# Folding two LayerNorms' gains and offsets into weights, choosing both samples' experts at once, and summing tokens while scaling

## The chip, the cores and the metric

One Trainium2 chip, one core. The metric is the device time of the whole program in microseconds (us), median over runs of the same kernel; each profile is one execution of it, with the program's names for tiles and the line numbers of the kernel.

## What is computed

64 samples pass through a patch tokenizer (8 x 8 patches of 3 x 28 x 28, a class token, 65 tokens), are joined with 128 text tokens (193 tokens of width 128), go through a Mamba block with attention and a feed-forward part, and at last through a mixture of experts that chooses one of 16 experts per sample. All is float32. Cut to what the change touches:

```python
# LN0 (no gain) -> Mamba m; then, with x the normalized input:
h1 = _ln(m + x, ln1_g, ln1_b)                      # ln1_g: "g1", ln1_b: "e1"
qkv = h1 @ mha_in_w.T + mha_in_b                   # 8 heads of 16
attn = softmax(q k / 4) v @ mha_out_w.T + mha_out_b
h2 = _ln(attn + h1, ln2_g, ln2_b)                  # "g2", "e2"
ff = gelu(h2 @ w1.T + b1) @ w2.T + b2
h = h + _ln(ff + h2, ln3_g, ln3_b)                 # "g3", "e3"
x = _layernorm(h)                                  # LN4, no gain
scores = softmax(mean(x, tokens) @ Wg + bg); idx = argmax(scores)
out = h + scores[idx] * (x @ We[idx] + be[idx])
```

## The kernel before, in words

Activations stand transposed, the 128 features on the partitions and the tokens along the row. Two samples make a pair of W = 386 columns, and the 32 pairs go through a software pipeline. Its stages are K (loads and tokenizer), F (LN0, input projection, step sizes `dt`), C (the state scan, in 8 chunks 0 to 7 of 4 states x 386 columns), A and B (LN1 and attention), E (LN2, feed-forward, LN3, LN4, experts; steps E2, E3, E4 are the LayerNorms).

The order of the work is written out by hand in the tuple `ORDER` (L75): 148 steps with a lag each. In iteration i, `program` issues step (name, lag) for pair i - lag, and every engine takes from the tuple, in this order, the steps that it owns. Engines are in order, so a step that waits holds all that stands behind it on its engine. Waits are semaphores, set by hand.

A chunk c of stage C is three VectorE instructions of 1544 columns: `C drv c` (L947, `dtu` times B), `C scan c` (L962, the recurrence), `C hc c` (L974, times C). TensorE adds the four states of the chunk into PSUM bank `yp` with identity matmuls (`C sum c`), and a slot of `hst` is free again after that. ScalarE makes the decays of a chunk (`C dec c`, L462). After chunk 7, `C g` (L980) multiplies the sum by the gate, and `C out` projects it.

The steps that the change touches. `A nrm` (`h1_out`) scales LN1: product with `g1` and the inverse root, two instructions of a Newton step, and an addition of `e1`. `E2 nrm` (`h2_out`) scales LN2 into `cen` and applies `g2` and `e2` with a second instruction. `E4 xm` (`xm_out`) scales LN4; `E msum` (`pool_tokens`) sums its tokens; `E lg` makes the logits on one partition; `E top` (`top`) takes the maximum and its index, for the samples one after the other; `E gate` makes the gate value and `E gbm` spreads it over 128 partitions on TensorE. GpSimd reads the indices and loads the experts' weights (`E wsel`). Ahead of the pipeline a preparation centers weights and makes biases (L830 to L881); the pipeline of ScalarE and TensorE waits for its end, `prep_done`.

Of the kernel before, what the change touches and what calls it, by code (L numbers as in the profile page):

```python
# [1169 lines left out]
```

## Time and profile before

| | |
|---|---|
| median of 3 runs | 2639.42 us (2634.63 to 2639.96) |
| the profiled execution, its own time | 2637.26 us |
| its span, first to last instruction | 2635.4 us |
| VectorE (DVE) busy | 2403.1 us, 91% |
| TensorE (PE) matmul busy | 2331.3 us, 88% |
| ScalarE (ACT) busy | 1649.4 us, 63% |
| GpSimd (POOL) busy | 122.0 us, 5% |
| mean granted TensorE clock | 0.956 |

Busy shares are averages over three parts: a start in which the pipeline fills, some thirty rounds that look alike, and an end in which stage C has no pair left. An instruction's duration overlaps that of its follower on VectorE by some 0.08 us, so the cost of an instruction in a row of them is the distance from its start to the next start.

### The profile page before, as it was taken

The page shows a single profiled execution, that of the slowest core. Times are in us where ns is not written, and L with a number is a line of the kernel's source. Part 1 is how long each engine was busy: PE and PEld are TensorE (multiplying, and loading weights), DVE is VectorE, ACT ScalarE, POOL GpSimd, SP SyncE. Part 2 cuts the span into 40 slices and gives each one's busy share as a digit, 9 for nine tenths or more (in the row PEclk, how much of TensorE's full clock was granted, in tenths as well). Part 3 has the DMA queues.
Part 4 walks back from the last instruction along what each step waited for, and adds up shares of the span by engine and source line. Part 5 has one row for each costly group of instructions (what it writes and reads, how often), then busy time and mean ns, then how long its engine had stood idle before and what let it go on. Part 6 is the DMA issues. An engine that isn't in the chain of part 4 may idle for free.

```text
span 2635.4 us, 34766 instructions
## 1 busy us (share of the span) xinstructions
PE 2331.3 (88%) x13210; PEld 1374.3 (52%) x13210; DVE 2403.1 (91%) x2155; ACT 1649.4 (63%) x2758; POOL 122.0 (5%) x164
## 2 busy tenths in 40 slices
PE   5789999999999999999999999999999999999775
PEld 3445555555555555555555555555555555555442
DVE  2999999999999999999999999999999999999931
ACT  2456666666766666676666676666666666666532
POOL 0000000000000000000000000000000000000000
PEclk9899999999999999999999999999999999999986
DMA  4323333232332332333323233332223333322200
GB/s 148 123 82 124 105 128 105 102 124 84 127 105 104 115 116 102 106 118 113 105 102 124 84 127 105 128 105 102 110 98 117 114 105 111 120 99 87 83 9 10
DMA packets 69113, 274.98 MB, mean 104 GB/s; under 512 B 8539, under 2 KB 30948, under 8 KB 65252
## 3 DMA queue, kind: packets, MB, share of 16 engines
q1 hardware_dynamic: 66900, 268.55, 28.8%
q0 software_dynamic: 2048, 4.23, 0.6%
q8 instruction: 104, 1.70, 0.3%
q14 instruction: 61, 0.50, 0.1%
HBM read 258.52 MB, written 14.23 MB: 103 GB/s over the span
## 4 chain that ended last, share of the span: by engine, by line
DVE 49%; PE 33%; issue 9%; ACT 8%; DMA 0%; SPq 0%; DVEq 0%; POOLq 0%; POOL 0%; ACTq 0%
DVE hst L962 20%; PE yp L572 13%; PE fe L572 12%; PE ap L572 8%; DVE hst L974 8%; DVE hst L947 7%; DVE negm L996 5%; DVE cen L829 3%; ACT dec L462 2%; ACT pT L489 2%; DVE dtu L829 2%; ACT sq L395 1%; DVE x L829 1%; ACT sq L388 1%; ACT dtu L441 1%
## 5 line engine op out<-in xcount | busy, mean ns | idle before, releaser
L962 DVE TENSOR_TENSOR_SCAN hst<-dec,hst 128x1544 f32<-128x1544 f32 x256 | 858.8, 3365 | 0.0
L572 PE MATMUL yp<-hst,ident_s 128*128 128x386 f32 x2048 | 759.0, 515 | 11.5 <-DVE hst L974 11.5
L462 ACT ACTIVATE dec<-dt,a_neg 128x384 f32<-128x384 f32 x1024 | 541.6, 604 | 92.8 <-DVE hst L962 88.7
L572 PEld LDWEIGHTS yp<-hst,ident_s 128*128 128x128 f32 x2048 | 390.2, 198 | 301.6 <-issue 75.2
L974 DVE TENSOR_TENSOR hst<-hst,bc_rep 128x1544 f32<-128x1544 f32 x256 | 449.8, 1757 | 0.0
L947 DVE TENSOR_TENSOR hst<-dtu,bc_rep 128x1544 f32<-128x1544 f32 x256 | 443.9, 1755 | 2.2 <-PE yp L572 1.5
L489 ACT ACTIVATE pT<-ap 128x1544 f32<-128x1544 f32 (+1 forms) x128 | 186.2, 1455 | 317.5 <-PE ap L572 316.8
L996 DVE TENSOR_REDUCE negm<-ap 128x8 f32<-128x1544 f32 (+1 forms) x128 | 224.0, 1750 | 17.7 <-PE ap L572 17.7
L572 PE MATMUL fe<-x,tap_s 128*128 128x386 f32 x512 | 174.9, 495 | 7.3 <-DVE x L829 7.3
L572 PE MATMUL ap<-kT,qT 32*128 32x193 f32 (+1 forms) x2048 | 125.2, 361 | 56.6 <-ACT rden L505 48.9
L572 PEld LDWEIGHTS fe<-x_t,tokw_s 112*128 112x128 f32 x1344 | 161.1, 196 | 17.8 <-issue 9.1
L572 PE MATMUL fe<-x_t,tokw_s 112*128 112x128 f32 x1344 | 167.1, 282 | 2.0 <-ACT dt L432 1.7
L572 PEld LDWEIGHTS ap<-kT,qT 32*128 32x128 f32 (+1 forms) x2048 | 79.6, 169 | 119.4 <-ACT rden L505 73.5
L572 PEld LDWEIGHTS fe<-x,tap_s 128*128 128x128 f32 x512 | 97.7, 191 | 79.7 <-DVE x L829 9.1
L572 PE MATMUL ap<-qT,kT 32*128 32x193 f32 (+1 forms) x2048 | 119.6, 348 | 17.6 <-DVE qT L1005 14.3
L572 PE MATMUL fe<-h,w_s 128*128 128x386 f32 x256 | 100.3, 516 | 38.1 <-ACT zs L417 28.8
L343 POOL TENSOR_TENSOR oT<-o_sb,rden 128x386 f32<-128x386 f32 x32 | 44.6, 1392 | 1904.1 <-ACT rden L507 1904.1
L541 ACT ACT_TABLE_LOAD x99 | 127.0, 1283 | 1.8
L572 PE MATMUL ap<-pT,v_s 128*32 128x193 f32 (+1 forms) x2048 | 98.6, 332 | 15.4 <-ACT pT L489 15.4
L572 PE MATMUL fe<-sq,mean_w 128*128 128x386 f32 x192 | 89.7, 552 | 23.5 <-ACT sq L388 23.5
L572 PEld LDWEIGHTS ap<-qT,kT 32*128 32x128 f32 (+1 forms) x2048 | 75.8, 162 | 65.5 <-DVE qT L1005 35.8
L572 PEld LDWEIGHTS ap<-pT,v_s 128*32 128x32 f32 (+1 forms) x2048 | 60.5, 110 | 65.9 <-ACT pT L489 35.3
(146 smaller groups left out, 2846.3 us busy)
## 6 DMA issues: line engine op xcount, KB each, us to landing
bc_rep<-bc_scratch SPq DMA_DIRECT2D x256, 772.0 KB, 5.2
x_t<-in_xh SPq DMA_DIRECT2D x32, 1176.0 KB, 9.2
h_scratch<-h_new SPq DMA_DIRECT2D x32, 193.0 KB, 5.7
h_res<-h_scratch SPq DMA_DIRECT2D x32, 193.0 KB, 2.6
out<-outb SPq DMA_DIRECT2D x32, 193.0 KB, 6.0
wsel<-in_wexp POOLq DMA_DIRECT2D x64, 64.5 KB, 2.1
h_new<-in_txt SPq DMA_DIRECT2D x32, 128.0 KB, 2.5
bc_scratch<-xd SPq DMA_DIRECT2D x32, 48.2 KB, 1.6
```

Source lines behind the costliest of these rows:

```text
L343: pool.tensor_tensor(oT[:, :, 0, :], o_sb[:, :, :], rden[:, :, :], ALU.mult).then_inc(s["o0_done"], 1)
L388: A(sq_t[:, :], cen_ps, ACT.Square, bias=bias).then_inc(s[f"ln{k}_sq"], 1)
L395: A(rstd_t[:, :], var_ps, ACT.Ln, bias=eps_s[:, :]).then_inc(s[f"ln{k}_lnv"], 1)
L462: last = A(dec[:, slot, j, :, 1:T], src, ACT.Exp, scale=a_neg[:, k:k + 1])
L489: A(pT[0:n, t, :, :].rearrange("p (g e) q -> p g (e q)", g=4), ap[0:n, :, 0:W], ACT.Exp).then_inc(s["p_done"], 1)
L541: act.preload_act_table_set(want)
L572: return pe.matmul(out_ps, lhsT, rhs, start=first, stop=last)
L829: return V.scalar_tensor_tensor(out=out_, in0=in0, scalar=scalar, in1=in1, op0=op0, op1=op1)
L947: V.tensor_tensor(hst[:, c % SLOTS, :, :], dtu[:, par, half:half + 1, :].to_broadcast([128, NG, W]), bc_rep[:, g % 2, 0, :, :], ALU.mult). ...
L962: V.tensor_tensor_scan(x, dec[:, slot, :, :, :].rearrange("p j b t -> p (j b t)"), x, 0.0, ALU.mult, ALU.add).then_inc(s["scan_done"], 1)
L974: V.tensor_tensor(x, x, bc_rep[:, g % 2, 1, :, :], ALU.mult).then_inc(s["hc_done"], 1)
L996: V.tensor_reduce(negm[0:n, t, :, :, HD].rearrange("p e g -> p g e"), ap[0:n, :, 0:W].rearrange("p g (e k) -> p g e k", e=GRP), AX.X, ALU. ...
```

## The change

LN1 and LN2 no longer apply gain and offset. `g1` is multiplied into the query, key and value weights and into a new matrix `res1_s` (the centering matrix times `g1`) that adds the residual; `g2` in the same way into `w1_s` and `res2_s`. The offsets `e1` and `e2` go into the biases. This is done once, in the preparation, on TensorE and VectorE. `E4 xm` is one instruction per sample with an accumulator output, and `E msum` is gone. The logits of both samples stand on two partitions, so `E top` handles both at once; `gate` is made as a 2 x 128 tile by a reciprocal of a broadcast operand and turned into `gate_b` by a matmul with a 2 x 2 identity. `ORDER` is written anew. The diff, cut to its core:

```diff
+    ("E store", 5), ("F bc 0", 1), ("F sp_l", 1), ("E wsel", 4), ("C sum 5", 2), ("E gbc", 4), ("F dts", 1),
+    ("K mm0", 0), ("A qaug1", 3), ("F dtu", 1), ("A st10", 3), ("C hc 6", 2), ("K mm1", 0), ("A pr10", 3),
+    ("C scan 7", 2), ("E y2", 4), ("A st11", 3), ("K mm2", 0), ("A pr11", 3), ("C drv 0", 1), ("C sum 6", 2),
+    ("C dec 0", 1), ("K x", 0), ("E gbias", 4), ("C hc 7", 2), ("C dec 1", 1), ("A pv1", 3), ("C scan 0", 1),
+    ("C sum 7", 2), ("E outa", 4), ("B o_ev1", 3), ("B sel1", 3), ("K pos", 0), ("E out", 4), ("C g", 2),
+    ("F hstore", 0), ("F bc 1", 1), ("F mean", 0), ("B rd1", 3), ("C drv 1", 1), ("C out", 2), ("F sq", 0),
...
+    ("E hres", 3), ("K txt", -1), ("C dec 3", 1), ("E2 nrm", 3), ("C drv 3", 1), ("A qk", 2), ("C scan 2", 1),
+    ("F u", 0), ("A qk_ev", 2), ("F in_z", 0), ("A v", 2), ("C scan 3", 1), ("F zs", 0), ("C sum 1", 1),
+    ("A v_ev", 2), ("E f1a", 3), ("C hc 2", 1), ("A s00", 2), ("C drv 4", 1), ("E ga", 3), ("A max00", 2),
...
@@ TensorE, preparation @@
+            mm(ap[0:1, 1, 0:D], col("e1"), vw_s[:, :]).then_inc(s["vrow_mm"], 1)
+            for g in range(2 * GRP):
+                mm(ap[:, 0, 3 + g:4 + g], qkw_s[:, g, :], col("e1"))
+            for j in range(FC):
+                last = mm(ap[:, 0, 7 + j:8 + j], w1_s[:, j, :], col("e2"))
+            pe.wait_ge(s["vrow_done"], 1)
+            for g in range(GRP):
+                last = mm(ap[:, 1, g:g + 1], vrow[:, g, :, :].rearrange("p a b -> p (a b)"), unit_s[0:1, :])
+            last.then_inc(s["vrow_mm"], 1)
+            pe.wait_ge(s["bv_done"], 1)
             for g in range(GRP):
                 mm(ap[:, 0, 0:1], ow_s[:, g, :], col("bv", g), g == 0, False)
+            mm(ap[:, 0, 0:1], center_w[:, :], col("e1"), False, False)
...
+            mm(ap[:, 0, 1:2], center_w[:, :], col("e2"), True, False)
...
             pe.wait_ge(s["prep_done"], 1)
+            pe.wait_ge(s["folded"], 8)
@@ TensorE, pipeline @@
-                mm(ap[:, 0, 0:W], center_w[:, :], h1[:, par, :], True, False)
+                mm(ap[:, 0, 0:W], res1_s[:, :], h1[:, par, :], True, False)
-                mm(fe[:, 0, 0:W], center_w[:, :], h2[:, :], True, False)
+                mm(fe[:, 0, 0:W], res2_s[:, :], h2[:, :], True, False)
-                for b in range(PAIR):
-                    last = mm(fe[0:1, 0, b * E:b * E + E], msum[:, b:b + 1], wg_s[:, :])
+                mm(fe[0:PAIR, 0, 0:E], msum[:, :], wg_s[:, :]).then_inc(s["lg_mm"], 1)
-                mm(fe[:, 0, W:W + PAIR], ones_s[:, :], gate[:, :]).then_inc(s["gb_mm"], 1)
+                mm(fe[:, 0, W:W + PAIR], gate[:, :], ident_s[0:PAIR, 0:PAIR]).then_inc(s["gb_mm"], 1)
@@ VectorE, preparation @@
+            V.tensor_copy(vrow[:, :, :, 0:HD], ap[0:1, 1, 0:D].rearrange("p (g a b) -> p g a b", g=GRP, a=4)
+                          ).then_inc(s["vrow_done"], 1)
+            V.wait_ge(s["vrow_mm"], 2)
+            V.tensor_tensor(col("bv", 0, GRP), col("bv", 0, GRP), ap[:, 1, 0:GRP], ALU.add).then_inc(s["bv_done"], 1)
             V.wait_ge(s["bias_mm"], 1)
+            stt(col("bq", 0, GRP), ap[:, 0, 3:3 + GRP], HD ** -0.5, col("bq", 0, GRP), ALU.mult, ALU.add
+                ).then_inc(s["folded"], 1)
+            V.tensor_tensor(col("bk", 0, GRP), ap[:, 0, 3 + GRP:3 + 2 * GRP], col("bk", 0, GRP), ALU.add
+                            ).then_inc(s["folded"], 1)
+            V.tensor_tensor(col("b1", 0, FC), ap[:, 0, 7:7 + FC], col("b1", 0, FC), ALU.add).then_inc(s["folded"], 1)
+            for w, g in ((qkw_s[:, :, :].rearrange("p a b -> p (a b)"), "g1"), (vw_s[:, :], "g1"),
+                         (w1_s[:, :, :].rearrange("p a b -> p (a b)"), "g2")):
+                V.tensor_scalar(w, w, col(g), None, ALU.mult).then_inc(s["folded"], 1)
+            V.tensor_scalar(res1_s[:, :], center_w[:, :], col("g1"), None, ALU.mult).then_inc(s["folded"], 1)
+            V.tensor_scalar(res2_s[:, :], center_w[:, :], col("g2"), None, ALU.mult).then_inc(s["folded"], 1)
@@ VectorE, pipeline @@
-                stt(cen1[:, :], ap[:, 3, 0:W], col("g1"), rstd1[:, :], ALU.mult, ALU.mult).then_inc(s["ln1_nrm"], 1)
-                newton(1, a, h1[:, par, :], ap[:, 2, 0:W], cen1[:, :], cen1[:, :]).then_inc(s["h1_scaled"], 1)
-                V.wait_ge(s["h1_scaled"], a + 1)
-                V.tensor_scalar(h1[:, par, :], cen1[:, :], col("e1"), None, ALU.add).then_inc(s["ln1_out"], 1)
+                stt(cen1[:, :], ap[:, 3, 0:W], -0.5, rstd1[:, :], ALU.mult, ALU.mult).then_inc(s["ln1_nrm"], 1)
+                newton(1, a, h1[:, par, :], ap[:, 2, 0:W], cen1[:, :], h1[:, par, :]).then_inc(s["ln1_out"], 1)
-                stt(cen[:, :], ap[:, 0, 0:W], bo_c, sq2[:, :], ALU.add, ALU.mult).then_inc(s["ln2_nrm"], 1)
-                V.tensor_scalar(h2[:, :], cen[:, :], col("g2"), col("e2"), ALU.mult, ALU.add).then_inc(s["ln2_out"], 1)
+                stt(h2[:, :], ap[:, 0, 0:W], bo_c, sq2[:, :], ALU.add, ALU.mult).then_inc(s["ln2_out"], 1)
-                stt(xm[:, :, :].rearrange(flat), fe[:, 0, 0:W], e3_c, sq4[:, :], ALU.add, ALU.mult
-                    ).then_inc(s["ln4_out"], 1)
-                V.tensor_reduce(msum[:, :], xm[:, :, :], AX.X, ALU.add).then_inc(s["msum_done"], 1)
+                for b in range(PAIR):
+                    last = V.scalar_tensor_tensor(out=xm[:, b, :], in0=fe[:, 0, b * T:b * T + T], scalar=e3_c,
+                                                  in1=sq4[:, b * T:b * T + T], op0=ALU.add, op1=ALU.mult,
+                                                  accum_out=msum[:, b:b + 1])
-                for b in range(PAIR):
-                    V.max(top8[:, b, :], lg[:, b, :]).then_inc(s["top_done"], 1)
-                for b in range(PAIR):
-                    V.tensor_scalar(lgm[:, b, :], lg[:, b, :], top8[:, b, 0:1], None,
-                                    ALU.subtract).then_inc(s["lgm_done"], 1)
-                    V.max_index(idx8[:, b, :], top8[:, b, :], lg[:, b, :]).then_inc(s["idx_done"], 1)
+                V.max(top8[:, :], lg[:, :]).then_inc(s["top_done"], 1)
+                V.tensor_scalar(lgm[:, :], lg[:, :], top8[:, 0:1], None, ALU.subtract).then_inc(s["lgm_done"], 1)
+                V.max_index(idx8[:, :], top8[:, :], lg[:, :]).then_inc(s["idx_done"], 1)
-                V.reciprocal(gate[:, :], den2[:, :]).then_inc(s["gate_done"], 1)
+                V.reciprocal(gate[:, :], den2[:, :].to_broadcast([PAIR, 128])).then_inc(s["gate_done"], 1)
```

What the new `ORDER` moves, engine by engine: on VectorE `C g` stood behind `C hc 7`, `C drv 0`, `C drv 1` and now stands behind `C hc 7`, `C scan 0`, `K pos`; on TensorE `A pv1` stood behind `C sum 7` and now stands ahead of it, `E f1a` stood ahead of `A qk` and now stands behind `A v`; on SyncE `F bc 1` stood first behind the chunk it waits for and now stands behind `K x` and `F hstore`. The lags between the stages, seen from stage C, stay as they were, but for steps that cross the border of a round.

## Rows read from the trace of the kernel before

**Rows 1.** The page's first part: busy time, share of the span, instructions.

```profile
PE 2331.3 (88%) x13210; PEld 1374.3 (52%) x13210; DVE 2403.1 (91%) x2155; ACT 1649.4 (63%) x2758; POOL 122.0 (5%) x164
```

**Rows 2.** The instructions of one line, `C g`: first and last start.

```profile
L980 DVE TENSOR_TENSOR ypd<-yp,zs x32: 956/962/964, 126.7 to 2521.9; 128x772 f32<-128x772 f32 x32
```

**Rows 3.** Busy by stretch, two rounds; columns PE, PEld, DVE, ACT, POOL, clock, DMA.

```profile
1032.10:1108.20 76.10, 69.62 (x420) 41.48 (x416) 74.64 (x67) 51.30 (x87) 3.67 (x5) 1.00 0.32 112
...
1263.70:1342.80 79.10, 73.28 (x416) 42.87 (x412) 74.70 (x67) 51.29 (x87) 3.67 (x5) 0.94 0.33 114
```

**Rows 4.** The same view, ten microseconds inside a longer round.

```profile
1180.00:1190.00 10.00, 8.18 (x28) 4.27 (x28) 7.53 (x8) 7.59 (x13) 1.35 (x1) 0.53 0.42 158
```

**Rows 5.** Timeline of VectorE at `A nrm` and `E2 nrm`: start, duration.

```profile
1072.17 0.56 DVE L829 SCALAR_TENSOR_TENSOR cen<-h,cen 128x386 f32<-128x386 f32 x1
1072.77 0.42 DVE L989 TENSOR_SCALAR h<-cen,colt 128x386 f32<-128x386 f32 x1
1073.10 1.76 DVE L947 TENSOR_TENSOR hst<-dtu,bc_rep 128x1544 f32<-128x1544 f32 x1
1074.78 0.61 DVE L829 SCALAR_TENSOR_TENSOR cen<-ap,bias_c,sq 128x386 f32<-128x386 f32 x1
1075.43 0.48 DVE L1018 TENSOR_SCALAR h<-cen,colt 128x386 f32<-128x386 f32 x1
1075.83 1.76 DVE L974 TENSOR_TENSOR hst<-hst,bc_rep 128x1544 f32<-128x1544 f32 x1
```

**Rows 6.** The same timeline from `E4 xm` to the end of `E top`.

```profile
1030.31 0.62 DVE L829 SCALAR_TENSOR_TENSOR xm<-fe,bias_c,sq 128x386 f32<-128x386 f32 x1 [0.37 <-ACT sq L397]
1030.84 1.76 DVE L947 TENSOR_TENSOR hst<-dtu,bc_rep 128x1544 f32<-128x1544 f32 x1
1032.52 0.55 DVE L1038 TENSOR_REDUCE msum<-xm 128x2 f32<-128x386 f32 x1
1032.98 1.76 DVE L996 TENSOR_REDUCE negm<-ap 128x8 f32<-128x1544 f32 x1
...
1035.52 0.17 DVE L829 SCALAR_TENSOR_TENSOR lg<-fe,bg_s 1x32 f32<-1x32 f32 x1
...
1036.31 0.20 DVE L1053 TENSOR_SCALAR lgm<-lg,top 1x16 f32<-1x16 f32 x1
...
1036.59 1.74 DVE L996 TENSOR_REDUCE negm<-ap 65x8 f32<-65x1544 f32 x1
```

**Rows 7.** Groups of VectorE by shape: busy us, mean ns, idle before.

```profile
L829 DVE SCALAR_TENSOR_TENSOR cen<-ap,colt,sq 128x386 f32<-128x386 f32 x32 | 19.7, 615 | 7.5 <-ACT sq L397 7.5
L829 DVE SCALAR_TENSOR_TENSOR cen<-fe,sq 128x386 f32<-128x386 f32 x32 | 17.3, 539 | 3.8 <-ACT sq L397 3.8
L829 DVE SCALAR_TENSOR_TENSOR h_new<-fe,colt 128x128 f32<-128x128 f32 x32 | 11.0, 343 | 6.8 <-PE fe L572 6.8
L1062 DVE RECIPROCAL gate<-den 1x2 f32<-1x2 f32 x32 | 4.9, 153 | 1.1
```

**Rows 8.** Who waited for whom, VectorE, stretch 63 to 2519: total, times, longest.

```profile
DVE lg L829 <- PE fe L572: 28.3, 18, 1.7
DVE xm L829 <- ACT sq L397: 23.3, 30, 2.1
DVE ypd L980 <- PE yp L572: 20.9, 29, 0.7
```

**Rows 9.** The page's sixth part: a DMA issue, KB each, us to landing.

```profile
bc_rep<-bc_scratch SPq DMA_DIRECT2D x256, 772.0 KB, 5.2
```

**Rows 10.** Timeline of TensorE at the end of the preparation.

```profile
22.97 0.85 PE L572 MATMUL ap<-colt,ow_s 128*128 128x1 f32 x4
23.68 1.42 PE L572 MATMUL ap<-colt,center_w 128*128 128x1 f32 x6
25.35 6.58 PE L572 MATMUL fe<-x_t,tokw_s 112*128 112x128 f32 x42 [0.25 <-DVE bias_c L877]
```

**Rows 11.** The same timeline behind the last pair's `C g`.

```profile
2537.48 2.94 PE L572 MATMUL fe<-h,w_s 128*128 128x386 f32 x4 [5.65 <-DVE h L1018]
```

More of the change, by code:

```diff
@@ L131, in fusion_kernel @@
         wg_s = sb("wg_s", [128, E])
[L132 removed]
+        bg_s = sb("bg_s", [PAIR, E])
         ident_s = sb("ident_s", [128, 128])
@@ L148, in fusion_kernel @@
         dp_s = sb("dp_s", [128, H2, 128])
+        res1_s = sb("res1_s", [128, 128])
+        res2_s = sb("res2_s", [128, 128])
+        vrow = sb("vrow", [1, GRP, 4, QUAD])
         def col(name, i=0, n=1):
@@ L198, in fusion_kernel @@
         msum = sb("msum", [128, PAIR])
-        lg = sb("lg", [1, PAIR, E])
-        top8 = sb("top8", [1, PAIR, 8])
-        idx8 = sb("idx8", [1, PAIR, 8], U32)
-        top_seen = sb("top_seen", [1, PAIR, 8])
-        lg_seen = sb("lg_seen", [1, PAIR, E])
-        lgm = sb("lgm", [1, PAIR, E])
-        lge = sb("lge", [1, PAIR, E])
-        den2 = sb("den2", [1, PAIR])
-        gate = sb("gate", [1, PAIR])
+        lg = sb("lg", [PAIR, E])
+        top8 = sb("top8", [PAIR, 8])
+        idx8 = sb("idx8", [PAIR, 8], U32)
+        top_seen = sb("top_seen", [PAIR, 8])
+        lg_seen = sb("lg_seen", [PAIR, E])
+        lgm = sb("lgm", [PAIR, E])
+        lge = sb("lge", [PAIR, E])
+        den2 = sb("den2", [PAIR, 1])
+        gate = sb("gate", [PAIR, 128])
         gate_b = sb("gate_b", [128, PAIR])
@@ L219, in fusion_kernel @@
             "consts_in", "preset_done", "a_exp", "a_done", "scaled_done", "row_sum", "row_mean", "centered",
-            "bias_mm", "prep_done",
+            "bias_mm", "vrow_mm", "vrow_done", "bv_done", "folded", "prep_done",
             "x_in", "txt_in", "tok_mm", "tok_done", "h_out",
@@ L378, in _ @@
             act.wait_ge(s["a_done"], 1)
-            act.wait_ge(s["scaled_done"], 4)
+            act.wait_ge(s["scaled_done"], 3)
             act.wait_ge(s["prep_done"], 1)
+            act.wait_ge(s["folded"], 8)
             def square(k, sq_t, cen_ps, ready, bias=0.0, used=None):
@@ L519, in expert @@
             def expert(e, _):
-                act.wait_ge(s["lgm_done"], PAIR * e + PAIR)
-                A(lge[:, :, :], lgm[:, :, :], ACT.Exp).then_inc(s["lge_done"], 1)
+                act.wait_ge(s["lgm_done"], e + 1)
+                A(lge[:, :], lgm[:, :], ACT.Exp).then_inc(s["lge_done"], 1)
             def gated_out(e, _):
@@ L680, in qk @@
                 pe.wait_ge(s["ln1_out"], a + 1)
-                need(pe, "ln2_nrm", a)
+                need(pe, "ln2_out", a)
                 for g in range(2 * GRP):
@@ L787, in logits @@
             def logits(e, _):
-                pe.wait_ge(s["msum_done"], e + 1)
-                for b in range(PAIR):
-                    last = mm(fe[0:1, 0, b * E:b * E + E], msum[:, b:b + 1], wg_s[:, :])
-                last.then_inc(s["lg_mm"], 1)
+                pe.wait_ge(s["ln4_out"], e + 1)
+                mm(fe[0:PAIR, 0, 0:E], msum[:, :], wg_s[:, :]).then_inc(s["lg_mm"], 1)
             def gates(e, _):
                 pe.wait_ge(s["gate_done"], e + 1)
-                mm(fe[:, 0, W:W + PAIR], ones_s[:, :], gate[:, :]).then_inc(s["gb_mm"], 1)
+                mm(fe[:, 0, W:W + PAIR], gate[:, :], ident_s[0:PAIR, 0:PAIR]).then_inc(s["gb_mm"], 1)
             def expert(e, _):
@@ L834, in _ @@
                             (x0[:, :, :, 0:TAPS - 1], 0.0), (dec[:, :, :, :, 0:1], 0.0), (xd[0:32, :], 1.0),
-                            (v_s[:, :, :, :, HD:QUAD], 1.0), (negm[:, :, :, :, :], 0.0)):
+                            (v_s[:, :, :, :, HD:QUAD], 1.0), (negm[:, :, :, :, :], 0.0), (vrow[:, :, :, :], 0.0)):
                 V.memset(t_, val).then_inc(s["preset_done"], 1)
@@ L1084, in _ @@
                  "E hh": add_res,
-                 "E4 xm": xm_out, "E msum": pool_tokens,
+                 "E4 xm": xm_out,
                  "E top": top, "E gate": gate_out, "E gbc": gate_copy, "E gbias": gate_bias}
```

45 lines of the change are left out of this document (21 added, 24 removed), and 33 rows, old and new, of the table ORDER.

## The prediction

> **What bounds the kernel now.** I read the page's first part first. VectorE is busy 91% and TensorE 88% of the span [rows 1]. Both are near full, so the shares don't say which sets the time. The instructions of one step that occurs once per pair give the length of a round: `C g` starts first at 126.7 and last at 2521.9 us, so 31 rounds take 77.26 us each on average [rows 2]. The view by stretch shows what a round is made of. The undisturbed one of 76.10 us has VectorE busy 74.64 and TensorE 69.62 [rows 3]. VectorE lacks 1.46 us of a full round, of which two waits make 1.10: 0.37 before `xm` [rows 6] and 0.73 before `ypd`. The latter is 20.9 us over 29 waits [rows 8]. Everything else on VectorE follows without a gap. TensorE lacks 6.48. So VectorE bounds the round, and what is taken off it shortens the round as long as its inputs come in time.
>
> The other round shown takes 79.10 us. VectorE is busy the same 74.70, TensorE 73.28, and the granted clock averages 0.94 [rows 3]. Inside such a round there are ten microseconds at 0.53, which is the lower of the two levels, 1.2 GHz, for nearly all of them [rows 4]; TensorE had been at 1.00 before. Then `lg` waits for TensorE and `xm` waits longer: 28.3 us over 18 waits and 23.3 us over 30 [rows 8]. TensorE is thus the bound of some microseconds in the rounds whose clock falls. That costs 77.26 - 76.10 = 1.16 us per round on average, 36 us in all.
>
> **The change, part by part.** Costs on VectorE are distances from start to start.
>
> `A nrm`: the addition of `e1` goes. Now the last product starts at 1072.17, the addition at 1072.77 and the follower at 1073.10 [rows 5], 0.93 us. Without the addition the product is followed after its duration less the overlap, 0.56 - 0.09 = 0.47. Gain 0.46. The first instruction gets a constant in place of a column: 615 ns against 539 for the same form in LN0 [rows 7]. Gain 0.08.
>
> `E2 nrm`: two instructions from 1074.78 to 1075.83, 1.05 us [rows 5], become one. The same form, `xm`, is followed after 1030.84 - 1030.31 = 0.53 [rows 6]. Gain 0.52.
>
> `E4 xm` with `E msum`: 0.53 and 0.55 - 0.09 = 0.46 [rows 6], together 0.99. They become two instructions of 193 columns. Per column, 620 ns at 386 columns [rows 6] and 343 at 128 [rows 7] give 1.07 ns, so one of 193 lasts 0.41 and is followed after 0.33. Two are 0.66. The accumulator output is not in the trace. Bounds: nothing, or what a separate sum of half the columns costs, 0.46 / 2 = 0.23 each [rows 6]. I take 0.08 each, nearer to a short instruction's slot than to a second pass, since one column is written. Then 0.82, a gain of 0.17, with ends +0.33 and -0.13. The Trainium skill, "VectorE: DVE Perf Modes", section "Two Vector instructions with no wait between them", says that an operation that writes out its accumulator is two instructions. No run here shows it yet; by it the zero end is excluded.
>
> `E top`: 1035.52 to 1036.59 is 1.07 us. The second sample's subtraction and index search take from 1036.31 to 1036.59, 0.28 [rows 6]. They go. The second maximum goes too, some 0.1, but it also filled the time in which the first one's result landed, so I count nothing for it. Gain 0.28; on two partitions an instruction of the same columns costs the same.
>
> `E gate`: the reciprocal of 2 values lasts 153 ns [rows 7] and now makes 128 columns. At 1.07 ns for each of 126 more that is 0.13 us more. Its cost per column isn't in the trace; see the rivals. Loss 0.13.
>
> Sum on VectorE: 0.46 + 0.08 + 0.52 + 0.17 + 0.28 - 0.13 = 1.38 us per round. The steps occur 31 to 32 times, two of them at the end, where VectorE isn't full: 30 x 1.38 = 41 us. TensorE loses one logits product of two and otherwise does the same amounts: nothing in the sum, since its idle 6.48 covers it. ScalarE and GpSimd keep their work (63% and 5% busy [rows 1]), and the `E wsel` DMAs stay two.
>
> The new order. `C g` waits 0.73 today, behind `C hc 7` and two drives. Now a scan and `K pos` stand between, no shorter a cover than two drives of 1.7 us [rows 5], and on TensorE `A pv1` no longer stands behind `C sum 7` but ahead, while tokenizer products lie earlier. Laying the new order out by hand with the trace's distances, TensorE reaches `C sum 7` about 1 us after `C hc 7` ends, and `C g` waits about 0.3. `E4 xm` and `A qaug0` come out with a margin of 0.1 us or less, so some of their waits will stay. Per undisturbed round the idle time could be 0.3 to 1.8; I take 0.5, a gain of 0.6 or 18 us over 30 rounds. SyncE's queue: `F bc 1` now stands behind `K x` (1.2 MB) and `F hstore`, which waits for `K pos`, by the same layout some 3.6 us into the round; behind it are `C bc 2`, `E hres`, `K txt`. `C drv 2` needs it 9.5 us later, the median landing takes 5.2 [rows 9], so some 4 us are left for the sharing with `K x`. Cost nothing, and if that cover failed 1 to 3 us per round.
>
> The preparation. Today five small products (ten instructions) start at 22.97 and the pipeline's first product starts at 25.35 right behind `bias_c` [rows 10]. The last six of them take 1.42, the four before 0.71 [rows 10], so 0.21 us per instruction. In the new kernel TensorE issues 2 + 16, waits for the copy of `vrow` (free by then), issues 4, waits for `bv`, issues 14: 34 x 0.21 = 7.1 plus some 0.3 for the hand-over, so `bias_mm` comes at 30.4 in place of 25.1. VectorE then has nine short instructions where it had one: three additions at 0.08, two of 512 columns at about 0.35, three of 128 columns at 0.2, the copy: 1.9 in place of 0.2. Sum 5.3 + 1.7 = 7.0 us, all on the path, since the tokenizer's first product waits for it. Loss 7, bounds 4 and 9.
>
> The end. Behind the last `C g` the chain runs through `A nrm`, `A qk`, attention and all of E. The shorter steps on it are two `A`/`E2` savings of 0.5, and `xm`/`msum` and `top` at 0.45 once or twice: some 2 us. `E f1a` took 2.94 us ahead of `A qk` [rows 11] and now stands behind it, but other feed-forward work comes between later. I take 4 us of gain, bounds 1 and 7.
>
> **The sum** against the profiled execution's 2637.3: - 41 - 18 + 7 - 4 = - 56, so 2581. It stood 2.1 us below the median of the runs. Predicted for the median: 2583 us.
>
> **The rivals.**
>
> The reciprocal is slow per column. The trace shows it only at 2 values, 153 ns [rows 7], where no cost per column can show. If each took eight columns' time, 126 x 8 x 1.07 ns = 1.08 us instead of 0.13: 0.95 x 30 = 28 us more, 2611. The Trainium skill, "VectorE: DVE Perf Modes", section "Walkthrough: the 8-slice pipeline in each mode", says that reciprocal runs as an iterative divide with a repeat count of 8. Whether that count is paid per column no row here shows. Chance 0.12.
>
> The round is set by the loop through TensorE and ScalarE, and the waits before `xm` and `ypd` grow by what VectorE saves. For it: 30 and 29 waits at these places [rows 8], so the loop is never early. Against it: they are 1.1 us, and between them VectorE starts each instruction right behind the last, so the loop itself is drawn along by VectorE. Then only the ends count: 2639.4 + 7 - 4 = 2642, no change. Chance 0.05.
>
> TensorE's clock falls more and costs more, and the kernel gets slower. TensorE would be busy 69.6 of about 74.1 us, so its idle time shrinks from 6.5 to 4.5 and less of a fall is absorbed. The decision point: the 59 us of the rounds' gain are 2.0 per round; on top of today's 1.16 a round would have to lose 3.2, slightly more than the 79.10 us round does over the 76.10 one. So each round would have to look like that one. If each loses all that TensorE gained in busy time there, 73.28 - 69.62 = 3.66 [rows 3], the sum is worse by 2.5 x 30 = 75 us: 2658. Against it: today such rounds stand among full-clock ones, and nothing makes TensorE idler. Chance 0.05.
>
> The falls vanish, or the new order leaves VectorE no wait. Then up to 36 us more, and 18 more from waits: 2530 to 2555. Chance 0.13.
>
> **How the numbers follow.** My forecast has 0.65, with its own range of 2560 to 2605 from the bounds above (accumulator +-5, idle -5 to +20, ends +-5). The measurement tells 0.2%, 5 us, from no change. The slow-reciprocal and the vanishing-falls cases are faster too: 0.65 + 0.12 + 0.13 = 0.90. Same 0.05, slower 0.05. The range for 8 in 10 reaches to the neighbours' centres: 2548 to 2615.
>
> **What would show it.** The distance between `C g` starts falls from 76.10 to about 74.2 in undisturbed rounds, VectorE busy per round from 74.6 to about 73.4, TensorE busy stays near 69.5. The wait before `ypd` shrinks below 0.73. The first tokenizer product starts at about 32. Wrong would be a reciprocal row above 0.4 us, a new wait over 0.5 us in each undisturbed round (then the order, not the work, decides), or longer stretches at half clock.

## The result: 0.6% faster, a third of what was forecast

| | before | changed |
|---|---|---|
| median of 12 runs each | 2637.52 us (2629.36 to 2641.84) | 2620.39 us (2611.67 to 2630.89) |
| ratio to before, 95% interval | | 0.9939 (0.9922 to 0.9957) |
| profiled execution: own time, span | 2637.26, 2635.4 us | 2611.67, 2609.7 us |

The forecast was 2583 us, range 2548 to 2615. The direction was right, the size was not: a gain of 17 us in place of 56. (The profiled execution of the changed kernel is the shortest of its twelve, 9 us below their median; that of the kernel before is at its median.)

**The whole and the rounds.** The page's first part, to be read against [rows 1]:

```profile
PE 2327.2 (89%) x13172; PEld 1381.5 (53%) x13172; DVE 2378.4 (91%) x2037; ACT 1643.7 (63%) x2758; POOL 160.6 (6%) x164
```

VectorE's busy time fell by 24.7 us; the sum in the prediction needed 41. The view by stretch cuts each execution into three parts. Its columns are those of [rows 3]. Of the kernel before, 28 whole rounds in one row, and the end from the last `C g` on:

```profile
256.30:2427.90 2171.60, 1995.78 (x11536) 1181.73 (x11536) 2092.04 (x1849) 1436.75 (x2409) 103.01 (x141) 0.97 0.31 109
2521.90:2635.40 113.50, 67.58 (x346) 35.10 (x346) 22.95 (x55) 36.88 (x59) 5.63 (x9) 0.69 0.03 8
```

The same of the changed kernel, with an undisturbed round and a disturbed one (they answer to [rows 3]) and eight microseconds inside the latter (to [rows 4]):

```profile
263.60:2411.40 2147.80, 1987.83 (x11488) 1184.85 (x11484) 2068.79 (x1736) 1431.56 (x2409) 142.08 (x140) 0.98 0.31 110
2506.30:2609.70 103.40, 62.92 (x310) 32.16 (x308) 21.64 (x48) 36.15 (x58) 5.57 (x9) 0.73 0.03 9
...
1106.00:1185.20 79.20, 74.19 (x422) 43.63 (x418) 73.88 (x62) 51.21 (x87) 5.08 (x5) 0.94 0.30 108
1177.00:1185.00 8.00, 7.42 (x48) 3.17 (x50) 5.92 (x4) 5.04 (x10) 0.00 (x0) 0.57 0.10 32
1493.40:1568.90 75.50, 69.39 (x422) 41.66 (x414) 73.89 (x62) 51.13 (x87) 5.12 (x6) 1.00 0.32 113
```

The 28 rounds are 23.8 us shorter. They begin 7.3 later (263.6 for 256.3), and what follows them is 9.2 shorter (198.3 for 207.5): - 23.8 + 7.3 - 9.2 = - 25.7, the difference of the spans (9 us more than that of the medians, for the reason just given). An undisturbed round takes 75.4 or 75.5 us where it took 76.10, 0.65 less; 1.98 had been forecast. What the 28 rounds take beyond 28 undisturbed ones is the cost of the clock falls: 2171.6 - 28 x 76.10 = 41 us before, 2147.8 - 28 x 75.45 = 35 after. Only 5 of 28 rounds are at a clock of 1.00, 8 before. So the falls cost about as much as ever (in the median execution, at a mean clock of 0.950 for the 0.954 of the profiled one, rather more than these 35), and the missing gain is in the undisturbed round: 28 x (1.98 - 0.65) = 37 us, as much as the median missed the forecast by.

**VectorE in the changed kernel.** The timeline from the last step of `A nrm` on answers to [rows 5]:

```profile
1070.79 0.56 DVE L842 SCALAR_TENSOR_TENSOR h<-h,cen 128x386 f32<-128x386 f32 x1
1071.26 0.62 DVE L842 SCALAR_TENSOR_TENSOR h<-ap,bias_c,sq 128x386 f32<-128x386 f32 x1
1071.79 1.76 DVE L976 TENSOR_TENSOR hst<-dtu,bc_rep 128x1544 f32<-128x1544 f32 x1
```

The last product of `A nrm` is followed after 0.47, `E2 nrm` takes 0.53: both as forecast. Then `E4 xm` to `E gate`, which answers to [rows 6]:

```profile
1029.84 1.77 DVE L1023 TENSOR_REDUCE negm<-ap 128x8 f32<-128x1544 f32 x1 [0.46 <-PE ap L574]
1031.83 0.42 DVE L1059 SCALAR_TENSOR_TENSOR xm<-fe,bias_c,sq 128x193 f32<-128x193 f32 x1 [0.22 <-ACT sq L399]
1032.18 0.08 DVE L1059 DVE_READ_ACCUMULATOR xm<-fe,bias_c,sq 128x1 f32 x1
1032.18 0.41 DVE L1059 SCALAR_TENSOR_TENSOR xm<-fe,bias_c,sq 128x193 f32<-128x193 f32 x1
1032.52 0.08 DVE L1059 DVE_READ_ACCUMULATOR xm<-fe,bias_c,sq 128x1 f32 x1
1032.52 0.56 DVE L943 TENSOR_SCALAR sp_c<-sp_e 128x772 f32<-128x772 f32 x1
...
1034.66 0.15 DVE L842 SCALAR_TENSOR_TENSOR lg<-fe,bg_s 2x16 f32<-2x16 f32 x1
...
1035.43 0.93 DVE L842 SCALAR_TENSOR_TENSOR dtu<-dtu,sp_c 128x772 f32<-128x772 f32 x1
...
1038.15 0.94 DVE L1082 RECIPROCAL gate<-den 2x128 f32<-2x128 f32 x1
1039.02 1.69 DVE L976 TENSOR_TENSOR hst<-dtu,bc_rep 128x1544 f32<-128x1544 f32 x1
```

The two `xm` take 1032.52 - 1031.83 = 0.69 (forecast 0.82), `E top` takes 1035.43 - 1034.66 = 0.77 (forecast 0.79). The accumulator's read is an instruction of its own, as the section of the Trainium skill cited in the prediction says. But the follower starts at the same time as the read, so the read adds next to nothing: 0.69 is near the end of 0.66 that the prediction had excluded by that rule. The reciprocal holds VectorE for 0.87 us. The one of the kernel before, at the same step, held it for 0.09:

```profile
1038.45 0.15 DVE L1062 RECIPROCAL gate<-den 1x2 f32<-1x2 f32 x1
1038.54 1.02 DVE L829 SCALAR_TENSOR_TENSOR dtu<-sp_l,ln_unit,dtu 128x772 f32<-128x772 f32 x1
```

In the groups by shape (busy us, mean ns, idle before) the changed kernel's reciprocal, to be read against [rows 7], is:

```profile
L1082 DVE RECIPROCAL gate<-den 2x128 f32<-2x128 f32 x32 | 30.1, 941 | 1.1
```

And who waited for whom, the stretch of [rows 8]:

```profile
DVE negm L1023 <- PE ap L574: 49.7, 31, 2.7
DVE ypd L1009 <- PE yp L574: 21.9, 31, 4.7
...
DVE xm L1059 <- ACT sq L399: 10.8, 29, 1.0
```

The wait for `lg` has gone and the one for `xm` has halved, but the scores' maximum `negm` now waits. In the round that begins at 1029.4 (its clock falls only near its end), as in the undisturbed rounds of e9 below, the waits are 0.46 (`negm`), 0.22 (`xm`) and 0.56 (`ypd`), 1.24 together, where there had been 1.10.

**What TensorE waited for.** This view should have been read before the prediction. In the kernel before, in an undisturbed round (1498.60 to 1574.70), these are all of TensorE's waits:

```profile
1506.59 0.94 PE L572 MATMUL ap<-qT,kT 32*128 32x193 f32 x16 [0.38 <-DVE qT L1005]
1521.34 0.92 PE L572 MATMUL ap<-o_sb,spread_s 128*128 128x386 f32 x2 [0.61 <-ACT o_sb L497]
1525.43 0.92 PE L572 MATMUL ap<-sq,mean_w 128*128 128x386 f32 x2 [0.58 <-ACT sq L388]
1543.56 1.53 PE L572 MATMUL fe<-h,w_s 128*128 128x386 f32 x4 [0.99 <-ACT zs L417]
1548.36 1.15 PE L572 MATMUL ap<-vw_s,h 128*128 128x128 f32 x8 [0.67 <-ACT qT L470]
1560.14 1.48 PE L572 MATMUL fe<-u,xw_s 128*64 128x386 f32 x4 [0.42 <-ACT sq L395]
1567.73 1.52 PE L572 MATMUL ap<-pT,v_s 128*32 128x193 f32 x32 [0.35 <-ACT pT L489]
1570.78 0.92 PE L572 MATMUL fe<-sq,mean_w 128*128 128x386 f32 x2 [0.67 <-ACT sq L388]
1574.13 0.77 PE L572 MATMUL ap<-kT,qT 32*128 32x193 f32 x12 [1.79 <-ACT rden L505]
```

They sum to 6.46 of the 6.48 us that it is idle. Only the first, 0.38, ends with VectorE. The other 6.08 are trips from TensorE to ScalarE and back, with nothing queued between. This makes a second chain possible, 69.62 of products, 6.08 of trips and 0.38 of waiting for VectorE. That the three fill the round proves nothing by itself, since work and waits of any engine do; e4 and e12 below show that this chain, and not VectorE, holds the round of the old order.

### The profile page after: what moved, and what is told of

It reads as the page before. It is cut to its first block and busy times, and to the rows that moved or that the text cites. A ratio compares the mean times of both kernels' runs of the same rounds, so it can differ in the third digit from the quotient of the medians.

```text
span 2609.7 us, 34574 instructions
## 1 busy us (share of the span) xinstructions
PE 2327.2 (89%) x13172; PEld 1381.5 (53%) x13172; DVE 2378.4 (91%) x2037; ACT 1643.7 (63%) x2758; POOL 160.6 (6%) x164
## 5 line engine op out<-in xcount | busy, mean ns | idle before, releaser
L574 PE MATMUL yp<-hst,ident_s 128*128 128x386 f32 x2048 | 728.8, 499 | 11.7 <-DVE hst L1003 11.7
L574 PEld LDWEIGHTS yp<-hst,ident_s 128*128 128x128 f32 x2048 | 382.0, 193 | 268.3 <-issue 24.8
L574 PE MATMUL fe<-x_t,tokw_s 112*128 112x128 f32 x1344 | 176.3, 285 | 3.5 <-DVE bias_c L905 1.8
L346 POOL TENSOR_TENSOR oT<-o_sb,rden 128x386 f32<-128x386 f32 x32 | 34.1, 1066 | 1726.0 <-ACT rden L509 1726.0
L518 ACT ACTIVATE hid<-fe,colt 128x386 f32<-128x386 f32 x128 | 74.4, 582 | 74.4 <-PE fe L574 73.9
L574 PE MATMUL ap<-pT,v_s 128*32 128x193 f32 (+1 forms) x2048 | 111.2, 363 | 4.9 <-ACT pT L491 4.9
L574 PEld LDWEIGHTS ap<-qT,kT 32*128 32x128 f32 (+1 forms) x2048 | 74.9, 160 | 67.9 <-DVE qT L1032 34.7
L397 ACT ACTIVATE sq<-fe,eps_s 128x386 f32<-128x386 f32 x96 | 55.6, 579 | 77.8 <-PE fe L574 77.8
```

Of the source, the lines that this page charges most:

```text
L346: pool.tensor_tensor(oT[:, :, 0, :], o_sb[:, :, :], rden[:, :, :], ALU.mult).then_inc(s["o0_done"], 1)
L397: A(rstd_t[:, :], var_ps, ACT.Ln, bias=eps_s[:, :]).then_inc(s[f"ln{k}_lnv"], 1)
L518: A(hid[:, j, :], fe[:, j % 2, 0:W], ACT.Gelu, bias=col("b1", j)).then_inc(s["gelu_done"], 1)
L574: return pe.matmul(out_ps, lhsT, rhs, start=first, stop=last)
```

## The experiments

"Falls" is the time of 28 rounds less 28 times the undisturbed one, in the one execution that was profiled. The kernel before ran beside each group of experiments, and the ratios are to those runs: its median was 2638.73 us beside e1 to e4, 2632.41 beside e5 to e8, 2637.33 beside e9 to e12. A difference of a few us between runs of two groups means nothing.

| kernel | median us (runs) | ratio to before, 95% interval | undisturbed round | falls, us |
|---|---|---|---|---|
| e1 narrow gate | 2650.94 (12) | 1.005 (1.0032 to 1.0067) | none (74.90 by e7) | 80 |
| e2 new work, old order | 2633.17 (13) | 0.9976 (0.9962 to 0.999) | 76.50 | 28 |
| e3 old work, new order | 2725.1 (6) | 1.0321 (1.0296 to 1.0346) | none, shortest 79.3 | |
| e4 fold alone | 2647.45 (12) | 1.0036 (1.0016 to 1.0056) | 76.10 | 44 |
| e5 old, steps moved | 2639.6 (12) | 1.0019 (1.0003 to 1.0036) | 76.50 | 35 |
| e6 new work, old order, steps moved | 2620.49 (10) | 0.9953 (0.9934 to 0.9972) | 76.10 | 19 |
| e7 e1 with nine idle products | 2557.39 (5) | 0.9699 (0.9674 to 0.9724) | 74.90 | 0 |
| e8 before with ten | 2603.34 (6) | 0.9873 (0.9849 to 0.9897) | 76.10 | 8 |
| e9 changed with nine | 2578.27 (5) | 0.9781 (0.9758 to 0.9804) | 75.45 | 8 |
| e10 e1 with nine, elsewhere | 2633.28 (10) | 0.9935 (0.9902 to 0.9969), of its six shortest | none, shortest 76.9 | |
| e11 e1 with four | 2562.95 (4) | 0.9722 (0.9695 to 0.9749) | 74.90 | 7 |
| e12 new work, narrow gate, old order, with ten | 2607.82 (5) | 0.9888 (0.9865 to 0.9912) | 76.0 | 5 |

**e1_narrow_gate.** The changed kernel, with the reciprocal back on few values.

```diff
-    V.reciprocal(gate[:, :], den2[:, :].to_broadcast([PAIR, 128]))
+    V.reciprocal(rcp[:, :], den2[:, :])
+    V.wait_ge(s["rcp_done"], e + 1)
+    V.tensor_scalar(gate[:, :], ident_s[0:PAIR, 0:PAIR], rcp[:, 0:1], None, ALU.mult)
@@ TensorE, E gbm @@
-    mm(fe[:, 0, W:W + PAIR], gate[:, :], ident_s[0:PAIR, 0:PAIR])
+    mm(fe[:, 0, W:W + PAIR], ones_s[:, :], gate[:, :])
```

> The changed kernel with one edit: the reciprocal is taken of one value per sample, then a 2 x 2 identity is scaled by it, and the matmul spreads it with a matrix of ones. The reciprocal of 128 columns lasted 941 ns, with 0.87 us to the next start; the two short instructions should take about 0.35. Theory 1 (VectorE's work sets the round, so the long reciprocal ate a part of the gain): undisturbed round 75.46 - 0.5 = 74.9 to 75.0 us, median 15 to 20 us under that of the changed kernel, so about 2603. Theory 2 (the new order's waits for TensorE set the round, the reciprocal lies in slack): the wait before the first maximum of the second sample grows by 0.5 and the time stays at about 2620, within 5 us.

Measured: 2650.94, slower than the changed kernel and than the one before. VectorE does what was asked of it, 73.45 us busy a round, but every round's clock falls. A typical round and six microseconds inside it:

```profile
1195.30:1273.80 78.50, 73.60 (x418) 43.58 (x414) 73.45 (x63) 51.21 (x87) 5.13 (x5) 0.93 0.31 108
1268.00:1274.00 6.00, 4.88 (x36) 2.42 (x32) 4.41 (x2) 3.82 (x8) 0.18 (x1) 0.55 0.00 0
```

The expectation missed: less work on VectorE made the kernel slower, by the clock. Only with the clock held (e7 and e9) could the reciprocal be priced.

**e2_new_work_old_order** and **e3_old_work_new_order.** The two halves of the change, each alone: the changed kernel with `ORDER` of before (without `E msum`), and the kernel before with the new `ORDER` (`E msum` put behind `F poly0`).

```diff
-ORDER = (<the new one>)
+ORDER = (<that of before>)
```

> All of the change but the order of the work, which is that of the kernel before without its token sum. Theory 1 (work on VectorE decides): VectorE's busy time per round is 73.9 as in the changed kernel, waits as before (1.1), so the undisturbed round is 75.35 and the median 2637.5 - 0.75 x 30 + 5 to 7 for the preparation = about 2621, the same as the changed kernel: the new order gave nothing in the rounds. Theory 2 (the new order is what gained): the time stays at 2637 or above, because the loop through TensorE and ScalarE holds the round at 76.1 and the preparation adds 7.

> The kernel before with the new order alone (its token sum right behind the step that follows the scaling of the fourth LayerNorm). Theory 1: VectorE busy 74.64 per round, round 76.1 to 76.3, no gain in the rounds, but the end is shorter as in the changed kernel (some 5 to 10 us): 2628 to 2637. Theory 2: the order carries the gain of the changed kernel, so about 2612 to 2620, the 7 us of the preparation not being there.

Measured: the new work alone gains 0.2% (2633.17, between the two theories; the profiled execution, 2647.20, is the longest of the thirteen). Its undisturbed round is 76.50, longer than the 76.10 of before, with 0.58 us less for VectorE to do. TensorE's waits are those of the list above to 0.01 us, but for the first:

```profile
1205.56 0.94 PE L574 MATMUL ap<-qT,kT 32*128 32x193 f32 x16 [0.79 <-DVE qT L1032]
```

It was 0.38: the long reciprocal stands on VectorE shortly ahead of `qT`, and that is where the old order's chain passes through VectorE (see e4).

The new order alone loses 3.2%, outside both theories: no round is above a clock of 0.94, and the rounds looked at in small steps have two falls each. Neither half has the gain of both together.

**e4_fold_alone.** The kernel before with the folded gains and offsets (weights, preparation, `A nrm`, `E2 nrm`) and nothing else, in the old order.

```diff
-    mm(ap[:, 0, 0:W], center_w[:, :], h1[:, par, :], True, False)
+    mm(ap[:, 0, 0:W], res1_s[:, :], h1[:, par, :], True, False)
@@ VectorE, A nrm @@
-    V.tensor_scalar(h1[...], cen[...], col("e1"), None, ALU.add)
```

> The kernel before, old order, with only the gains and offsets of the first two LayerNorms folded into the weights (and the longer preparation). VectorE loses 0.46 + 0.08 + 0.52 = 1.06 us per round. Theory 1: undisturbed round 75.05, median 2637.5 - 32 + 7 = about 2613, better than the whole change, because the long reciprocal is not in it. Theory 2 (the waits before the scaling of the fourth LayerNorm and before the gating of the scan grow by what is saved): no more than 5 us from before, 2637 to 2644.

An undisturbed round of it:

```profile
1121.30:1197.40 76.10, 69.62 (x420) 41.42 (x416) 73.86 (x65) 51.43 (x87) 3.68 (x5) 1.00 0.32 114
```

VectorE has 0.78 us less to do than in [rows 3], and the round is the same to the last digit, with the same nine waits of TensorE. What VectorE saves turns into VectorE waiting: this is the prediction's second rival, though not at the places that it named. The waits before `ypd` and `xm` stay (0.73 and 0.43), and new ones stand before `negm` (0.41) and before a drive (0.39). The page's fourth part, the chain that ended last, of the kernel before and then of e4, and the two ends of e4's chain's way through VectorE:

```profile
DVE 49%; PE 33%; issue 9%; ACT 8%; DMA 0%; SPq 0%; DVEq 0%; POOLq 0%; POOL 0%; ACTq 0%
...
PE 74%; DVE 12%; ACT 8%; issue 4%; DMA 0%; POOLq 0%; POOL 0%; DVEq 0%; ACTq 0%; SPq 0%
...
1120.03 1.76 DVE hst L980
...
1128.76 0.48 DVE qT L1036
```

Before, the walk goes through VectorE for half of the span, since VectorE's chain is nearly as long. With VectorE a little lighter it goes through TensorE for three quarters, and through VectorE only from behind `E4 xm` to `qT`, some 9 us a round. What is saved outside that stretch, as in `A nrm` and `E2 nrm`, shortens nothing; what is added in it, as e2's reciprocal, lengthens the round. The median, 2647.45, is above both ranges. The 9 us by which the kernel is slower lie mostly ahead of the rounds, which begin 9.1 us later (265.4 for 256.3).

**e5_old_two_moved** and **e6_new_two_moved.** If the trips set the round, moving three steps so that two of the trips overlap ought to shorten it. In the order of before, and in e2's with the narrow gate:

```diff
-    ("E4 mean", 3), ("E4 sq", 3), ("A o_ev0", 2), ("E4 var", 3), ("F poly0", 0),
-    ("C hc 5", 1), ("A sel0", 2), ("E4 rstd", 3), ("F sp_q", 0), ("E4 xm", 3), ("C drv 7", 1), ("A rd0", 2),
+    ("E4 mean", 3), ("A o_ev0", 2), ("E4 sq", 3), ("A sel0", 2), ("F poly0", 0),
+    ("C hc 5", 1), ("E4 var", 3), ("A rd0", 2), ("E4 rstd", 3), ("F sp_q", 0), ("E4 xm", 3), ("C drv 7", 1),
```

> The kernel before, nothing changed in its work, with three steps moved in its order: the evacuation and the row-sum product of the first sample's attention stand ahead of the square and the variance product of the fourth LayerNorm, and its logarithm ahead of that LayerNorm's inverse root. In the undisturbed rounds TensorE waited 6.46 us for others, of which 0.67 before that variance product and 1.79 before the next scores; now each of these round trips has the other's product to fill it. Theory 1 (TensorE with its round trips to ScalarE sets the round of the old order at 76.10, VectorE only follows): TensorE's waits fall by about 2.3, the undisturbed round comes down to what VectorE's own work allows, 75.0 to 75.3, median 2637.5 - 25 to 33 = about 2608, if the stretches at the half clock stay as they are. Theory 2 (VectorE sets the round): at most the wait of 0.37 before the scaling goes, so 75.7 and a median of about 2626. Theory 3 (the stretches at the half clock decide): the undisturbed round falls but is seldom seen, and the median stays at 2637 or rises.

> The changed kernel's work with the narrow reciprocal of e1, in the old order with the same three steps moved as in e5. VectorE's work is 73.4 per round. Theory 1: undisturbed round 73.7 to 74.6, median 2637.5 - 50 + 6 = about 2590, faster than the changed kernel. Theory 3: stretches at the half clock in every round as in e1, 77 or more per round, median 2625 to 2650.

e5 missed: 76.50, no shorter. In its undisturbed round TensorE waits 2.90 us for VectorE (1.42 for `negm`, 0.83 for `qT`, 0.65 for `msum`) where it had waited 0.38: the two trips (0.67 and 1.79) are gone, and waits for VectorE stand in their place. With the new work (e6) the round is 76.10, above the 73.7 to 74.6 expected, and half of the rounds are undisturbed. The three moved steps don't shorten the chain.

**e7_new_narrow_filled** and **e8_old_filled.** The test of the clock: products that compute nothing, identity times zeros, added to the sum of `yp` that is open then. In e7 four stand before `F dt`, three before `E4 mean`, two before `A s10`, where TensorE otherwise waits for ScalarE; in e8 ten, at `F xp`, `E4 var` and `A s10`.

```diff
+def filler(n, m):
+    if 0 <= m < NP:
+        for _ in range(n):
+            mm(yp[:, 1, 0:120], ident_s[:, :], zeros_s[:, :], False, False)
 def dt_proj(f, _):
+    filler(4, f - 1)
     pe.wait_ge(s["xd_evac"], 2 * f + 2)
```

> e1 (the changed kernel with the narrow reciprocal) with products of the identity with zeros added on TensorE, in the three places where it waits ahead of and in the stretch in which the clock falls: 4 before the wait for the step-size inputs, 3 before the mean product of the fourth LayerNorm, 2 before the scores of the second sample, nine a round. They add zeros to the open sum of the scan. Theory A (the clock falls because TensorE does little just before): the rounds at 78.5 with a mean granted clock of 0.93 go, the rounds come to 75.0 to 75.5 at 1.00, and the median falls from 2651 to about 2595. Theory B (the falls have nothing to do with idle time there): mean granted clock stays at 0.93, rounds at 78.5 or longer by up to the 2 us that the fillers take, median 2650 to 2700.

> The kernel before with ten such products a round, where its TensorE waits round about the fall: 1 before the wait for the gate inputs, 2 before the variance product of the fourth LayerNorm, 7 before the scores of the second sample. Theory A: all rounds come to 76.1 at a granted clock of 1.00, median 2637.5 - 30 to 40 = about 2602. Theory B: the falls stay as in the kernel before (rounds of 77.3 to 79.3 among those of 76.1), median 2637 to 2650.

Measured: TensorE got about 2 us more work a round, and e7 is 94 us faster than e1 (2557.39 for 2650.94). The timeline of TensorE at the critical place in e1, without filler:

```profile
1265.95 1.56 PE L575 MATMUL fe<-xd,dtw_s 9*128 9x386 f32 x4 [1.08 <-ACT xd L427]
1267.44 1.77 PE L575 MATMUL ap<-pT,v_s 128*32 128x193 f32 x32
1269.75 1.62 PE L575 MATMUL fe<-hh,center_w 128*128 128x386 f32 x2 [0.53 <-ACT dt L435]
```

And in e7:

```profile
1303.57 1.15 PE L576 MATMUL yp<-zeros_s,ident_s 128*128 128x120 f32 x8
1304.72 1.56 PE L576 MATMUL fe<-xd,dtw_s 9*128 9x386 f32 x4
1306.21 1.52 PE L576 MATMUL ap<-pT,v_s 128*32 128x193 f32 x32
1307.66 0.93 PE L576 MATMUL yp<-zeros_s,ident_s 128*128 128x120 f32 x6
1308.51 0.89 PE L576 MATMUL fe<-hh,center_w 128*128 128x386 f32 x2
```

In e1 the clock falls to its lower level, 1.2 GHz, during the products with `v_s`, which take 1.77 for 1.52; the two for `E4 mean` take 1.62 where e7's take 0.89. Up to there TensorE waits 1.08 us and works on 9 of its 128 rows, then on 32 of its 128 columns. Filled, TensorE stays at 2.4 GHz. Whether the waits or the products on few rows and columns bring the fall was not tried apart; in the kernel before it stands right behind the same products, with 0.35 us of waiting in that stretch. The 28 rounds of e7, and one of them:

```profile
262.50:2359.90 2097.40, 2004.70 (x11989) 1230.44 (x11988) 2054.20 (x1764) 1430.24 (x2409) 143.71 (x140) 1.00 0.33 113
...
1236.30:1311.20 74.90, 71.59 (x436) 43.94 (x432) 73.37 (x63) 51.07 (x87) 5.14 (x5) 1.00 0.33 114
```

All 28 are of 74.8 to 75.0 us. So theory A held, with more gain than it expected. The same remedy gives the kernel before 76.10 or 76.20 in 22 of 28 rounds and 2603.34. The Trainium skill, "TensorE: Matmul & The Clock Gate", section "A second HAM failure mode: psum-queue depth-cycling", says of another kernel, in bf16, that short idle times between groups of products make the clock swing between its levels. The two timelines fit that, with waits of 1.08 and 0.53 us that are filled in e7.

**e9_changed_filled.** The changed kernel with its wide reciprocal and e7's filler (of 112 columns).

> The changed kernel as it is (wide reciprocal of 2x128) with nine idle products (4 before `F dt`, 3 before `E4 mean`, 2 before `A s10`; 112 columns each) that add zeros to the open sum. Theory A (the changed kernel lost its gain to clock falls, and the wide reciprocal costs only the VectorE time that its row shows): rounds of 75.4 to 75.5 us at a granted clock of 1.00, 0.5 to 0.6 above the 74.90 of the narrow gate with the same filler, so 2557 + 31 x 0.55 = 2574, between 2568 and 2580. Theory B (the wide reciprocal is covered by a wait of VectorE once the clock is full): 74.9 and 2557. Theory C (the reciprocal's full 0.87 us against 0.13): 75.6 and 2580.

Measured: 2578.27; 23 of 28 rounds take 75.4 or 75.5 us, 0.55 more than e7's. The gate holds VectorE that much longer: 0.87 above against 1245.35 - 1245.03 = 0.32 in e7:

```profile
1245.03 0.15 DVE L1093 RECIPROCAL rcp<-den 2x1 f32<-2x1 f32 x1
1245.22 0.22 DVE L1095 TENSOR_SCALAR gate<-ident_s,rcp 2x2 f32<-2x2 f32 x1
1245.35 1.75 DVE L987 TENSOR_TENSOR hst<-dtu,bc_rep 128x1544 f32<-128x1544 f32 x1
```

So at this place the round pays for VectorE's time one for one, and theory A held. It does so in the old order too (e2 76.50, e12 76.0), so this pair alone doesn't show that VectorE as a whole binds the new order. For that speaks that in e7's undisturbed round TensorE's three waits (1.14, 1.21 and 0.82 of 3.31 us idle) all end with VectorE; work taken off VectorE elsewhere in the new order was not tried. The two kernels are 21 us apart, 28 x 0.55 = 15 of it in the undisturbed round; most of the rest is in the five falls that e9 keeps and e7 doesn't (its filler is also 8 columns narrower).

**e10_filled_elsewhere** and **e11_four_fillers.** Is it the place or the amount? All nine products before `C sum 1`, half a round away; and only the four before `F dt`.

```diff
@@ e10: state_sum(c) @@
+    if c == 1:
+        filler(9, m)
     pe.wait_ge(s["hc_done"], NCH * m + c + 1)
```

> The narrow gate with nine idle products of 120 columns again, but all ahead of `C sum 1`, half a round before the place where the clock falls. Theory A (what TensorE does in the stretch just before the fall counts): falls as in the narrow gate without filler, rounds of 78 us at 0.93, 2645 to 2660. Rival (any more work in the round keeps the clock): rounds near 75 at 1.00, 2560. Rival (the filler's gain was something else than the clock, such as its delay of `F dt`): also near 2650.

> The narrow gate with only the four idle products before `F dt`. Theory A: part of the falls stays, rounds between 75.5 and 77, 2575 to 2625. If the first gap alone decides, all rounds are at 1.00 and 74.9: 2555 to 2560. If the gaps before `E4 mean` and `A s10` decide, nothing changes: 2650.

e10: no round at 1.00; the ten runs lie in two groups, 2611 to 2618 and 2648 to 2669, and the profiled one (2668.9) is the longest of all. Its fall begins at nearly the same place as e1's, 1 us earlier, behind the same wait of 1.08. A round of it and its last 7.7 us:

```profile
1211.60:1289.70 78.10, 74.09 (x432) 44.60 (x428) 73.45 (x63) 51.22 (x87) 5.15 (x6) 0.95 0.32 109
1282.00:1289.70 7.70, 7.12 (x47) 3.32 (x49) 5.69 (x4) 5.04 (x10) 0.01 (x1) 0.53 0.10 32
```

The same nine products are worth some 94 us in the waits just ahead of the fall. Elsewhere they are worth nothing in half of the runs and some 36 in the other half (2614 in their middle, for 2650.94), of which no trace was kept; even that group is over 50 us above e7. The place counts, then; that the amount counts for nothing is not shown. With four of nine (e11), 24 of 28 rounds are at 74.9 or 75.0 and the median is 2562.95, below the range of its theory A; the first wait does most of it.

**e12_new_work_old_order_filled.** The clock held, the least work on VectorE, the old order.

> The new work with the narrow gate, in the old order, with the ten idle products that the kernel before got. Theory A (in the old order the trips from TensorE to ScalarE and back set an undisturbed round, whatever VectorE saves): rounds of 76.1 at 1.00, VectorE busy 73.4; 2603 + 8 of the preparation - 4 to 10 of the end, 2601 to 2608. Rival, the forecast's own step (VectorE bounds the round in either order): rounds of 74.9, 2560 to 2570.

```profile
1101.30:1177.30 76.00, 71.81 (x438) 43.96 (x434) 73.52 (x64) 51.40 (x87) 3.81 (x5) 1.00 0.30 105
```

Measured: 76.0 us with 2.5 us of slack on VectorE, 2607.82 in all. Theory A held. Beside e7, of the same work, the new order is worth 1.1 us a round and 50 us in the medians (40 in the profiled executions), in round, falls and end together; beside e8, of the same order, the new work is worth 0.1 a round and nothing in all.

## Why the prediction missed, step by step

**"So VectorE bounds the round, and what is taken off it shortens the round"**: the step that failed. In the order of before TensorE with its trips to ScalarE holds the round, and VectorE's own chain is only a little shorter (it waits 1.10 of 76.10 us); only the second was read. Taking 0.78 us off VectorE left the round at 76.10 (e4), and with 2.5 us of slack on VectorE it is still 76.0 (e12). So the new work alone gains nothing, where the sum had 41 us for it. With the new order the same work gives 74.90 (e7), and there the forecast's account, VectorE's work plus its waits, is the fitting one; it missed by the two terms below. The rival "the round is set by the loop through TensorE and ScalarE" had 0.05. It was right for the old order. Against it stood that VectorE starts each instruction right behind the last, which holds for the shorter of two nearly equal chains as well.

**The waits, a gain of 0.6 a round**: measured, a loss of 0.14 (1.10 to 1.24), since `negm` waits now. 0.74 too much, 22 us over 30 rounds. The layout by hand looked at `C g` and `xm` and not at `A max10`. The measured 1.24 lies within the prediction's own bounds of 0.3 to 1.8, but the range of the forecast took the upper one with 20 us, where (1.8 - 0.5) x 30 is 39.

**`E gate`, a loss of 0.13**: mis-sized. 126 columns more take 941 - 153 = 788 ns (153 in [rows 7]), 6.3 ns each and not 1.07. Start to start the loss is 0.87 - 0.09 = 0.78, which is 0.65 more than forecast, 20 us over 30 rounds. The rival of the slow reciprocal named 2611 for eight columns' time each. Measured are 6.3 / 1.07 = 5.9 of them; the repeat count of 8 that the Trainium skill gives for the reciprocal, as cited in the prediction, is of that size but not that number. A row above 0.4 us was one of the prediction's signs of being wrong.

**The other terms on VectorE** (`A nrm`, `E2 nrm`, `xm`, `top`) came out within 0.13 us of their forecast, together 0.13 better (`xm` with `msum` 0.99 - 0.69 = 0.30 for 0.17).

Together 0.74 + 0.65 - 0.13 = 1.26 of the 1.33 us by which the undisturbed round is longer than forecast (75.45 for 74.12). What was gained in it, 0.65 us, is 18 us over 28 rounds.

**The falls, taken as unchanged**: 41 us before and 35 after in the profiled executions, so about right in size, and wrong as a fixed cost. They range from 0 to 80 us between kernels whose work on TensorE hardly differs (e7, e1), more than the change itself is worth. The words "nothing makes TensorE idler" counted idle time per round, not where it lies.

**The preparation, 7 us**: the first tokenizer product starts at 30.89 in place of 25.35 [rows 10], 5.5 later (forecast 7), and the first whole round 7.3. The forecast's own list makes 36 instructions on TensorE and not the 34 that it added up; they take 5.8 us, 0.16 each and not 0.21. Not tried by itself; e4 has 9.1.

**The end, a gain of 4**: from the last `C g` it takes 103.4 for 113.5, 10 less and outside the bounds of 1 and 7, to the forecast's favour. TensorE is busy 4.7 us less there at a clock of 0.73 for 0.69. How much of it is the clock was not tried.

Still open: what in the stretch ahead of it brings the fall, why e10's runs fall into two groups, and why the fall comes in some of the changed kernel's rounds and in all of e1's.
